# One phase in place of two: projection, normalisation and cross-attention, tile by tile

**Profile.** One profiled execution on the slowest core, in us unless ns is written; L12 is line 12 of the kernel. 1 busy time (PEld: TensorE's weight loads), 2 busy tenths in 40 slices (PEclk: granted clock), 3 DMA queues, 4 the chain that ended last, 5 costly groups with the idle time before them and its releaser, 6 DMA issues. The chain is left out here.

```text
span 3853.4 us, 53748 instructions
## 1 busy us (share of the span) xinstructions
PE 3510.2 (91%) x16392; PEld 2134.2 (55%) x16392; DVE 2233.3 (58%) x3777; ACT 1597.1 (41%) x2855; POOL 1702.5 (44%) x510
## 2 busy tenths in 40 slices
PE   7998999999999999999996698599996869999999
PEld 6884444444444444444442476343433648888887
DVE  4446788888888888888882344345543842222222
ACT  3221666666666666666665232133343331111111
POOL 0001888887888888888887121233233200000000
PEclk9996999999999999999998799555556989999999
DMA  4546446574646546474434444766542762111110
GB/s 164 186 161 156 100 88 132 108 154 87 133 99 135 120 92 133 104 154 99 100 79 114 142 175 172 156 139 127 124 95 101 274 211 74 44 44 44 44 44 22
DMA packets 184386, 455.68 MB, mean 118 GB/s; under 512 B 23218, under 2 KB 47560, under 8 KB 158588
## 3 DMA queue, kind: packets, MB, share of 16 engines
q1 hardware_dynamic: 163708, 318.26, 28.9%
q0 software_dynamic: 18432, 134.23, 17.3%
q10 hardware_dynamic: 2048, 0.53, 0.1%
HBM read 198.35 MB, written 119.34 MB: 82 GB/s over the span
## 5 line engine op out<-in xcount | busy, mean ns | idle before, releaser
L1597 DVE TENSOR_REDUCE self_part_max<-self_first 128x1 f32<-128x512 f32 x2048 | 1279.0, 676 | 305.5 <-PE self_first L1454 302.3
L1555 ACT ACTIVATE self_expo<-self_second 128x512 f32<-128x512 f32 x2048 | 1068.5, 602 | 696.2 <-PE self_second L1470 664.1
L1403 POOL TENSOR_TENSOR self_pair_sum<-self_expo 128x2048 f32<-128x2048 f32 x192 | 883.3, 4601 | 115.6 <-ACT self_expo L1555 89.6
L1454 PE MATMUL self_first<-self_k,self_q 96*128 96x512 f32 x2048 | 887.8, 441 | 42.1 <-DVE self_part_max L1597 24.4
L1470 PE MATMUL self_second<-self_q,self_k 98*128 98x512 f32 x2048 | 816.0, 402 | 13.4 <-ACT self_expo L1555 13.3
L1454 PEld LDWEIGHTS self_first<-self_k,self_q 96*128 96x128 f32 x2048 | 396.3, 194 | 561.5 <-DVE self_part_max L1597 440.3
L1483 PE MATMUL self_weighted<-self_expo,self_v_sb 128*32 128x512 f32 x4096 | 547.5, 606 | 8.9 <-ACT self_unscaled L1567 6.7
L1470 PEld LDWEIGHTS self_second<-self_q,self_k 98*128 98x128 f32 x2048 | 390.2, 191 | 109.5 <-ACT self_expo L1555 47.0
L1949 DVE CAST mlp_h_high<-mlp_h 128x512 fp32r<-128x512 f32 x128 | 54.9, 429 | 506.9 <-PE mlp_out_sum L61 506.9
L1924 ACT ACTIVATE mlp_h<-mlp_hidden_sum,mlp_b_col 128x512 f32<-128x512 f32 x128 | 88.3, 690 | 603.1 <-PE mlp_hidden_sum L61 603.1
L1403 POOL TENSOR_TENSOR self_half_sum<-self_expo 128x2048 f32<-128x2048 f32 x64 | 292.9, 4582 | 88.4 <-ACT self_expo L1555 88.4
(11 more groups left out here) (166 smaller groups left out, 4337.5 us busy)
## 6 DMA issues: line engine op xcount, KB each, us to landing
self_half_sum<-self_pair_sum POOLq DMA_DIRECT2D x128, 1024.0 KB, 7.2
self_k<-k_t SPq DMA_DIRECT2D x96, 256.0 KB
cross_q_hold<-cq_t SPq DMA_DIRECT2D x24, 1024.0 KB, 12.2
cross_q_move<-cq_t SPq DMA_DIRECT2D x24, 1024.0 KB, 14.2
self_q<-q_t SPq DMA_DIRECT2D x93, 256.0 KB, 4.6
qkv_x<-in_x SPq DMA_DIRECT2D x8, 1024.0 KB, 5.9
v<-qkv_v_sb SPq DMA_DIRECT2D x32, 256.0 KB, 2.0
q_t<-qkv_r_high SPq DMA_DIRECT2D x32, 256.0 KB, 2.0
```

Source lines behind the costliest of these rows:

```text
L1403: nc.gpsimd.tensor_tensor(to, expo[:, t % p_slots], expo[:, (t + 1) % p_slots], ALU.add).then_inc(pair_done, 1)
L1454: nc.tensor.matmul(first[:, in_ring[n]], q[0:base, c % q_slots, a, s * P:(s + 1) * P], k[0:base, c // stages_per_group % 2, a, k0:k0 + TOK ...
L1555: nc.scalar.activation(expo[:, t % p_slots, a], second[:, n % ring], ACT.Exp, scale=scale).then_inc(exp_done, 1)
L1597: nc.vector.tensor_reduce(part_max[:, a * SUB + s, k:k + 1], first[:, in_ring[n]], AX_X, ALU.max).then_inc(first_read, 1)
```

**Timings so far.**

- median of three: 3851.54 us
- profiled execution, its own time: 3855.14 us
- span of its profile: 3853.4 us
- mean granted TensorE clock: 0.899 of full
- PE busy: 3510.2 us (91%)
- DVE, POOL, ACT busy: 2233.3, 1702.5, 1597.1 us
- phase `mid`, first to last matmul: 2163 to 2398 us
- phase `cross`, first to last second pass: 2449.7 to 2915.9 us

**Task.**

```python
def block_forward(x, codebook_embeds, codebook_mask, ...):
    ...                                            # self-attention
    x = x + sa @ sa_proj_w.T
    xn = layer_norm(x, ln1_w, ln1_b)
    q = _heads(xn @ q_w.T)
    k = _heads(codebook_embeds @ k_w.T)
    v = _heads(codebook_embeds @ v_w.T)
    attn = jnp.einsum('bhnd,bhmd->bhnm', q, k) * SCALE
    attn = jax.nn.softmax(attn + bias, axis=-1)
    ca = _merge(jnp.einsum('bhnm,bhmd->bhnd', attn, v)) @ ca_proj_w.T
    ...                                            # layer norm and MLP
```

**Change tried.** The calls of `token_phase` for `mid` and of `attention_phase` are replaced by one `cross_phase`, which handles one tile of 512 tokens with all 16 heads at a time; `order_of_work`, `attention_phase` and the scratch `cq_t` go. Queries are stacked by copies within SBUF. Keys of both batches are loaded once, and the gain of the normalisation is folded into the query weights, its shift into a bias. Periods overlap three tiles: in tile t's second pass, TensorE turns tile t+1 and makes its queries; the first projection sub-tile of tile t+2 follows, and the other three are spread over the first pass of tile t+1. Tile 0 and tile 1 are projected ahead of the first period.

```diff
-    token_phase(nc, "mid", x, ln1_w, ln1_b, attn=self_t, proj_w=sa_w, x_out=x1, qk=[(cq_w, cq_t)])
-    attention_phase(nc, "cross", cq_t, ck_t, cv, cross_t, batch_keys, 4, mask_rows)
+    cross_phase(nc, "cross", x, self_t, sa_w, ln1_w, ln1_b, cq_w, ck_t, cv, mask_rows, x1, cross_t)
...
+    # TensorE; project and result are generators of 12 matmuls each
+    def first_pass(t, h):
...
+        if h >= 2:
+            pe.wait_ge(first_read, n_heads * t + h - 1)
+        for s in range(SUB):
+            mm = nc.tensor.matmul(score[:, u + s // 2, s % 2 * keys:(s % 2 + 1) * keys],
+                                  q[0:score_rows, h, s * P:(s + 1) * P], k[0:score_rows, b, h], ...)
...
+    def firsts(t, projects):
+        for h in range(n_heads):
+            first_pass(t, h)
+            if projects and h < 12:
+                some(projects[h // 4], 3)
+            if h == half_heads + 1:
+                turn_max(t, 0)
+        turn_max(t, 1)
+    def period(t):
+        has_next, has_after = t + 1 < tiles, t + 2 < tiles
+        for g in range(groups):
+            work = result(t + 1, g - 1) if g > 0 and has_next else iter(())
+            for n in range(per_group):
+                second_pass(t, g * per_group + n)
+                if g == 0 and has_next and n % 2 == 1:
+                    turn(t + 1, n // 2)
+                if n == 2:
+                    groups_of(t, g)      # weigh(t, g-1), add_up(t, g-2)
+                if n >= 2:
+                    some(work, 2)
+        if has_next:
+            rest(result(t + 1, groups - 1))
+        groups_of(t, groups)
+        if has_after:
+            rest(project(t + 2, 0))
+        if has_next:
+            firsts(t + 1, [project(t + 2, s) for s in range(1, SUB)] if has_after else None)
...
+    # VectorE, beside the first pass
+    def firsts(t, after):
+        for h in range(n_heads):
+            maxima(t, h)                 # one reduce of 128x616 for each head
+            if after is not None:
+                if h in (4, 8, 12):
+                    add_projection(after, h // 4)
+                    stats_of(after, h // 4)
+                if h == 12:
+                    for s in range(SUB):
+                        moments_of(after, s)
+                    var_of(after)
+            if h == half_heads + 1:
+                split_max(t, 0)
+        split_max(t, 1)
+        if after is not None:
+            for s in range(SUB):
+                norm(after, s)
+    def divide(t, g):
...
+        for part in range(pieces):       # 4 pieces of 128 columns, in PSUM
+            nc.vector.reciprocal(total[:, cols], total[:, cols]).then_inc(inverse_done, 1)
```

More of the change, by code:

```diff
@@ L501, in _ @@
                 body(tiles - 1, 1, False, False)
[L504 to L577, removed]
@@ L580, in attention_phase, with cross_phase @@
[L580 to L598, removed]
+def cross_phase(nc, name, x_in, attn, proj_w, ln_w, ln_b, q_w, k_t, v, mask_rows, x_out, out):
+    tokens, dim = x_in.shape
+    tiles = tokens // TOK
+    chunks = dim // P
+    batches, keys = mask_rows.shape[0], mask_rows.shape[2]
+    tiles_per_batch = tiles // batches
@@ L599, in attention_phase @@
     heads = HEADS_PER_GROUP
+    groups = dim // P
+    n_heads = heads * groups
     scale = 1.0 / math.sqrt(HEAD_DIM)
-    masked = mask_rows is not None
     base = 3 * HEAD_DIM
-    score_rows = base + (2 if masked else 0)
+    score_rows = base + 2
     exp_rows = score_rows + 2
-    long = keys >= TOK
-    n_k = -(-keys // P)
+    n_k = 2
     width = keys // n_k
[L608 to L692, removed]
-        else:
-            put(("divide", r, of), last_sum, 0)
-            put(("take_weighted", r, of), last_sum, 0)
-            put(("take_total", r, of), last_sum, 0)
@@ L720, in attention_phase @@
-    traffic.sort(key=lambda event: event[0])
-    assert len([event for event in traffic if event[1] == "store"]) == r_tiles
+    assert width * n_k == keys and width <= P
+    per_group = heads * n_k
+    n_seconds = groups * per_group
+    units = groups * n_k
+    e_slots = 4
+    pair_slots = 2
+    r_slots = 2
+    s_ring = 3
+    d_ring = 3
+    pieces = 4
+    halves = 2
+    half_heads = n_heads // halves
+    half_cols = half_heads * SUB
+    d_uses = [("project", 0, s) for s in range(SUB)] + [("turn", 0, c) for c in range(chunks)]
@@ new lines, in cross_phase @@
+    d_uses += [("result", 0, g) for g in range(groups)] + [("project", 1, s) for s in range(SUB)]
+    d_uses += [("maximum", 0, h) for h in range(halves)]
+    for t in range(tiles):
+        if t + 1 < tiles:
+            d_uses += [("turn", t + 1, c) for c in range(chunks)] + [("result", t + 1, g) for g in range(groups)]
+            if t + 2 < tiles:
+                d_uses += [("project", t + 2, s) for s in range(SUB)]
+            d_uses += [("maximum", t + 1, h) for h in range(halves)]
+    d_place = {use: n for n, use in enumerate(d_uses)}
@@ new lines, in cross_phase @@
+        gain = m.sbuf("gain", [P, chunks])
+        shift = m.sbuf("shift", [P, chunks])
+        q_bias = m.sbuf("q_bias", [P, groups])
+        identity = m.sbuf("identity", [P, P])
+        ones = m.sbuf("ones", [P, HEAD_DIM])
+        k = m.sbuf("k", [P, batches, n_heads, keys], F32R)
+        q = m.sbuf("q", [P, n_heads, TOK], F32R)
+        v_sb = m.sbuf("v_sb", [P, batches, n_k, dim])
+        x = m.sbuf("x", [P, SUB, dim])
+        a_raw = m.sbuf("a_raw", [P, chunks, TOK])
+        xn = a_raw
@@ L753, in attention_phase @@
-        q_hold_loaded = [m.sem(f"q_hold_loaded{h}") for h in range(len(head_sets))]
-        q_move_loaded = m.sem("q_move_loaded")
-        max_loaded = m.sem("max_loaded")
+        score = m.psum("score", [P, s_ring + 1, TOK])
+        total = m.psum("total", [P, TOK])
+        dense = m.psum("dense", [P, d_ring, TOK])
+        weighted = score[:, s_ring]
+        w_raw = [expo[:, n] for n in range(2)]
+        w_loaded = [m.sem(f"w_loaded{n}") for n in range(2)]
+        w_high_done = m.sem("w_high_done")
@@ L912, in _, with load_x @@
-                for _, what, n, of in traffic:
-                    if what == "store" and of == -1:
-                        store_out(stages - 1, n)
-                for u in range(n_acc):
-                    sp.wait_ge(out_stored[u], 16 * stages * r_tiles // n_acc)
+                x_view = x_in.rearrange("(t s p) d -> t p s d", p=P, s=SUB)
+                x_out_view = x_out.rearrange("(t s p) d -> t p s d", p=P, s=SUB)
+                def load_x(t):
+                    ge(sp, x_stored, 16 * t)
+                    ge(sp, xn_ready, SUB * t)
+                    sp.dma_start(x[:], x_view[t]).then_inc(x_loaded, 16)
@@ new lines, in store_out @@
+                def store_out(t, g):
+                    ge(sp, mean_done, groups * t + g + 1)
+                    sp.dma_start(out[g * P:(g + 1) * P, t * TOK:(t + 1) * TOK], mean[:, g % 2]).then_inc(
+                        out_stored[g % 2], 16)
+                def period(t):
+                    if t + 2 < tiles:
+                        load_attn(t + 2)
+                        load_x(t + 2)
+                    for g in range(groups):
+                        if g == 1 and t > 0:
+                            store_out(t - 1, groups - 1)
+                        if g > 1:
+                            store_out(t, g - 2)
+                        if t + 1 < tiles:
+                            stack_q(t + 1, g)
+                    store_out(t, groups - 2)
+                    if t + 2 < tiles:
+                        store_x(t + 2)
@@ new lines, in _ @@
+                sp.dma_start(v_sb[0:width], v.rearrange("(b k p) d -> p b k d", p=width, k=n_k)).then_inc(v_loaded, 16)
+                store_x(0)
+                load_attn(1)
+                load_x(1)
+                sp.wait_ge(rows_set, 2)
+                for g in range(groups):
+                    stack_q(0, g)
+                store_x(1)
+                for t in range(tiles):
+                    period(t)
+                store_out(tiles - 1, groups - 1)
+                sp.wait_ge(x_stored, 16 * tiles)
@@ L918, in _ @@
+                for u in range(2):
+                    sp.wait_ge(out_stored[u], 16 * tiles * groups // 2)
             @block.gpsimd
@@ new lines, in project @@
+                def project(t, s):
+                    if s == 0:
+                        pe.wait_ge(a_ready, t + 1)
+                        if t == 0:
+                            pe.wait_ge(w_ready, 1)
+                    to = dense_free(("project", t, s))
+                    cols = slice(s * P, (s + 1) * P)
+                    for c in range(chunks):
+                        high, low = w_high[:, 0, c], w_low[:, 0, c]
+                        nc.tensor.matmul(to, a_high[:, c, cols], high, start=c == 0, stop=False)
+                        yield
+                        nc.tensor.matmul(to, a_high[:, c, cols], low, start=False, stop=False)
+                        yield
```

(282 more changed lines are left out.)

525 lines of the change are left out of this document (201 added, 324 removed).

**Forecast.** TensorE was taken to bound both phases, the cross phase at half clock. Seven tiles of 75 us less 15, a last of 40 and a start of 95 make 645 us, not 790: about 3705 us, range 3590 to 3830.

**Outcome.** Change in run time: -4.3%.

Before, the kernel took 3850.47 us, after it 3687.09 us (medians of four executions each; ratio 0.957, 95% interval 0.9548 to 0.9592): 163 us faster. The prediction was 3705 us, range 3590 to 3830.

What follows compares the result with a forecast made beforehand.

Steps and rivals of the forecast that it cites:

- The attention's matmuls never bring the clock back, dense ones do: Cross phase before: its matmuls stay at 0.50 of the clock; 84 dense matmuls per tile should lift it for most of a tile.
- The clock fell in the gap between the phases: Kernel before: TensorE's clock fell to 0.50 in the wait for loads between first and cross phase, 18.89 us busy.
- The gap of about 50 us between the phases goes: Between first and cross phase: the change removes the gap of about 50 us and the round trip of the queries.
- A tile takes 75 us: 55 of work at full clock, 12 of waits, 8 of half-clocked work: Fused phase: TensorE needs 30 + 25 = 55 us a tile, plus 12 waits and 8 half-clocked; seven tiles make 525 us.
- 15 us less for the period without projections: Fused phase: the one tile without projection takes 15 us off the 525 us of seven tiles.
- The last tile takes 40 us: End of the fused phase: the last tile, after the seven of 75 us, takes about 40 us.
- The serial start takes 95 us: Ahead of the seven tiles: weights, two projections and first maxima take 95 us.
- VectorE's reciprocals and maxima are hidden: Each tile: reciprocals cost VectorE 14 us but are hidden; maxima of 0.8 us each make the first pass about 20 us.

**Why the prediction was right, and which of its terms were off.**

The main cause of the 163 us: before, the cross-attention ran for 481 us at half of TensorE's clock. The fused kernel puts the projections' matmuls of 128x128 by 512 among it, and a full period of a tile runs at 0.87 to 0.92 of the clock. Over the whole stretch that changed, TensorE is busy 508 us where it was busy 651, for about the same number of matmuls, and 622 us pass in place of 789. With the fusion kept and the dense matmuls gathered in blocks, a period of a tile took 90 us instead of 67, at a clock of 0.69, and the kernel 3853.66 us, as before the change: the fusion by itself gains nothing.

Whether the fusion is needed beyond giving the dense matmuls a place is in part argued. With the clock lifted to 0.80 in the old kernel, by 512 added matmuls of 128 rows, waits for the next stage's keys grew from 10 to 60 us, and the kernel took 3874.14 us. That run pays for its added matmuls, so it doesn't show what the clock alone would be worth there. With the same number of added matmuls of 98 rows the clock stayed at 0.50, and the kernel took 4025.78 us.

Point by point:

- *The attention's matmuls never bring the clock back, dense ones do.* Right. In the kernel before, the cross-attention stayed at 0.50 for 481 us, with windows busy 47.78 us of 50. The new kernel's last tile has no dense matmuls and ran at 0.50 for 57 us, 10 of them (2712 to 2722) without a pause. In the run with blocks the clock was back at 1.00 in the dense block. The Trainium skill, "TensorE: Matmul & The Clock Gate", section "Part 1: The HAM clock gate (the "warmup" mystery)", says that the clock is set by how busy TensorE has been recently. That agrees with the falls behind waits. It doesn't agree with the old kernel with 98-row matmuls added, where a window had TensorE busy for 50.00 us of 50 at 0.50, and here the measurement decides.
- *The clock fell in the gap between the phases.* True of that execution, but a clock given back behind the gap doesn't last either. With matmuls of 128 rows added in the first stage, the old kernel had 1.00 at the end of that stage, fell in the wait of 10 us ahead of the next, and stood at 0.50 in the stages behind it.
- *The gap of about 50 us between the phases goes.* It does, but the fused phase has idle time of its own, 39 us of it in its start. Over the whole stretch TensorE is idle 114 us in place of 138, so 24 of the 167 us come from less idle time and 143 from less busy time.
- *A tile takes 75 us: 55 of work at full clock, 12 of waits, 8 of half-clocked work.* Each term was somewhat too large, and together they are the largest error: five full periods took 66.8 us on average. TensorE was busy for 58.4 us of that and idle for 8.4. Windows of 0.5 us put 6 to 15 us of a period's busy time at 0.50, so the half clock cost an estimated 3 to 7 us (5 on average), which leaves about 53 us of work at full clock.
- *15 us less for the period without projections.* It was only some 2 us less, 64.6 us, and there the reasoning failed: its first pass has no dense matmuls, and ran at 0.50. The seven periods together took 464 us, where 510 were forecast.
- *The last tile takes 40 us.* 57 us, 40 of them busy at 0.50 and 17 idle: about 12 us for each head group, and 9 us for the last sums and division. The prediction priced it near full clock against its own argument that only dense matmuls bring the clock back.
- *The serial start takes 95 us.* 101 us.
- *VectorE's reciprocals and maxima are hidden.* The reciprocals are; the maxima only in part. VectorE is busy 42.5 us of 66, and one maximum took 793 ns, where 0.8 us was estimated. But over five periods TensorE waited 14.2 us for the maxima in the first pass and 8.2 us for the normalisation at the turns, and in each full period the clock falls between the two.

The errors of -46, +17 and +6 us leave 622 us, where 645 were forecast. That the total came within 18 us of the measured time is partly luck, as the periods and the last tile erred in opposite directions.

The placement of three projection sub-tiles between the row maxima is worth 35 us of the 163: with them in one block ahead of the first pass the kernel took 3722.19 us.

**What to carry to other kernels.**

A phase that is "90% busy" may be busy at half clock: read the granted clock beside the busy time before calling it bound. If it never rises there, look for full-size matmuls elsewhere in the program that have to be done anyway, and spread them through the phase rather than add idle ones. Then check that its loads can keep up with twice the speed, and leave no stretch, such as a last tile, without its share.

**What the runs showed of the hardware.**

- 98x128 by 512 matmuls, two ahead of each pair of first-pass matmuls, left the clock at 0.50 with TensorE busy for 50.00 of 50 us; 128x128 by 512 in the same places gave 1.00 in the first maxima and 0.80 over the phase, and the kernel was 152 us faster for it. The two sets differ in rows and in the values that they read (the 98 rows hold low parts and constants); which of the two matters wasn't separated.
- Matmuls need not fill 128 rows for the clock to rise behind them. In the self-attention, which is the same in every kernel here, matmuls of 96 rows by themselves stayed at 0.50 for some 50 us, though busy nearly all the time. Then matmuls of 98 rows by 512 alternated with them, and the clock rose to 1.00. In the run with blocks it rose between 378 and 379 us, ahead of the first weighted sum over 128 rows at 380.4. Its windows (length, TensorE busy and count, weight loads, VectorE, ScalarE, GpSimd, clock, DMA share, GB/s):

```profile
325.00:375.00 50.00, 47.96 (x82) 22.81 (x82) 48.16 (x82) 0.00 (x0) 6.92 (x1) 0.50 0.83 182
375.00:380.00 5.00, 5.00 (x15) 3.91 (x15) 4.51 (x8) 3.25 (x6) 0.00 (x0) 0.62 0.00 0
380.00:385.00 5.00, 5.00 (x29) 2.30 (x28) 3.86 (x7) 3.27 (x7) 3.64 (x1) 1.00 0.01 3
```

What set these apart from the added matmuls of 98 rows, which lifted nothing, stays open.

- The clock of the cross-attention fell within one wait of about 3 us in the run with blocks. In the kernel after it also fell in bursts of weighted sums at 2602 and 2671 us, with only 1.01 and 1.05 us of waiting just ahead of them.
